# Bias rows of the first group in layer 0: sampling distances moved from VectorE to GpSimd, first clips and copies reordered, sampling passes in halves

**Profiler page.** How to read it: one execution, slowest core, us unless ns; L and a number is a source line. 1 busy time by engine, 2 the same in 40 slices (tenths; PEclk the granted TensorE clock), 3 DMA queues, 4 the chain that set the end, 5 groups by cost and what they waited for, 6 DMA issues and landing times. The chain is left out here.

```text
span 5500.0 us, 121958 instructions
## 1 busy us (share of the span) xinstructions
PE 4527.8 (82%) x43590; PEld 3486.0 (63%) x43590; DVE 3914.5 (71%) x7821; ACT 3289.1 (60%) x5832; POOL 2945.2 (54%) x2155
## 2 busy tenths in 40 slices
PE   2898989897978797951855685999997999999996
PEld 1665666565656564630422344777776999999996
DVE  4777777676777776767988948999984556656664
ACT  1766667676767676741543435566554777767774
POOL 0646455464645454632633536888882444444474
PEclk9998989898889898975877897999998999999998
DMA  4000000000000000013543421111103000000467
GB/s 156 17 33 17 33 17 27 23 23 27 18 23 26 17 18 32 18 50 89 172 132 121 133 93 41 39 50 39 49 29 145 0 0 0 0 0 0 31 53 161
DMA packets 354862, 268.55 MB, mean 49 GB/s; under 512 B 285104, under 2 KB 286384, under 8 KB 348272
## 3 DMA queue, kind: packets, MB, share of 16 engines
q1 hardware_dynamic: 351440, 258.00, 16.5%
q10 hardware_dynamic: 2976, 4.59, 0.2%
HBM read 156.27 MB, written 67.11 MB: 41 GB/s over the span
## 5 line engine op out<-in xcount | busy, mean ns | idle before, releaser
L528 POOL TENSOR_TENSOR l_probs<-l_probs,l_inv 128x1024 f32<-128x1024 f32 x256 | 497.7, 1949 | 576.9 <-DVE l_inv L937 576.9
L1988 POOL TENSOR_TENSOR l_sum<-l_sum,l_prod 128x1024 f32<-128x1024 f32 x224 | 539.0, 2406 | 111.2 <-ACT l_prod L2085 93.0
L2168 DVE SCALAR_TENSOR_TENSOR l_acc<-l_xpad,l_w,l_acc 128x1024 f32<-128x1024 f32 x448 | 574.5, 1289 | 14.8 <-ACT l_acc L2069 1.3
L773 ACT ACTIVATE l_probs<-l_probs,l_shift 128x256 f32<-128x256 f32 x1024 | 506.7, 496 | 98.0 <-DVE l_shift L922 97.5
L607 PEld LDWEIGHTS l_upper<-l_rows_T,l_hats 128*64 128x64 f32 x16384 | 510.9, 140 | 85.4 <-issue 83.6
L607 PE MATMUL l_upper<-l_rows_T,l_hats 128*64 128x64 f32 x16384 | 546.7, 226 | 1.2 <-issue 1.2
L514 POOL TENSOR_TENSOR l_hats<-l_table,l_place 128x256 f32<-128x256 f32 x256 | 218.1, 852 | 560.6 <-DVE l_place L874 375.0
L518 POOL TENSOR_TENSOR l_hats<-l_table,l_place 128x1024 f32<-128x1024 f32 x256 | 515.0, 2012 | 0.0
L904 DVE COPY l_rows_T<-l_lower 128x1024 f32<-128x1024 f32 x256 | 313.4, 1224 | 170.4 <-PE l_lower L591 170.4
L591 PE MATMUL l_lower<-l_hats,l_rpe 32*128 32x256 f32 x4096 | 309.0, 417 | 140.4 <-DVE l_hats L898 69.5
L922 DVE CUSTOM_DVE_ANT_0 l_probs<-l_lower,l_bias 128x256 f32<-128x256 f32 x1024 | 370.0, 418 | 61.1 <-PE l_lower L622 43.1
(11 more groups left out here) (331 smaller groups left out, 11463.4 us busy)
## 6 DMA issues: line engine op xcount, KB each, us to landing
stat_xs<-in_x SPq DMA_DIRECT2D x8, 2048.0 KB, 23.4
l_hats<-in_x SPq DMA_DIRECT2D x8, 2048.0 KB, 8.0
l_xraw<-in_x SPq DMA_DIRECT2D x8, 2048.0 KB, 8.7
after_layer<-l_xraw SPq DMA_DIRECT2D x64, 256.0 KB, 2.0
l_xblk<-after_layer SPq DMA_DIRECT2D x32, 512.0 KB, 4.8
l_xsum<-after_layer SPq DMA_DIRECT2D x32, 512.0 KB, 5.6
l_xres<-after_layer SPq DMA_DIRECT2D x32, 512.0 KB, 3.8
after_layer<-l_res SPq DMA_DIRECT2D x32, 512.0 KB, 4.1
```

The source lines that it names most:

```text
L528: pool.tensor_tensor(part, part, inv[:, u, cols].rearrange("c (j o) -> c j o", o=1).to_broadcast([C, 4, KEYS]), ALU.mult).then_inc(scaled_ ...
L773: act.activation(probs[:, u, m, :], probs[:, u, m, :], ACT.Exp, scale=-1.0, bias=shift[:, u, m:m + 1], accum_out=sums[:, u, m:m + 1]).then ...
L1988: pool.tensor_tensor(part33(blk), part33(blk), rows(prod33[:, j % PRODUCTS, :]), ALU.add).then_inc(added33, 1)
L2168: last = dve.scalar_tensor_tensor(acc, src, tap, acc, op0=ALU.mult, op1=ALU.add)
```

**Old kernel.**

- time, median of 3: 5495.95 us (5494.83 to 5501.83)
- profiled execution: time, span: 5501.75 us, 5500.0 us
- busy over the span: PE 82%, DVE 71%, ACT 60%, POOL 54%
- mean granted TensorE clock: 0.901
- L898 clips, L751 absolute values: one of each for each of 256 rows of keys
- L881, sampling distance: 32 instructions, median 1104 ns
- L892, product of the weights: 8 instructions, median 2564 ns

**Computes.**

```python
pos = offset + ref_points(Hk, Wk)[None]
xs = grid_sample(x.reshape(B * G, gc, H, W), pos[..., ::-1])     # "sampling"
xs = (xs * dm).reshape(B, C, 1, n)
k = conv1x1(xs, wk).reshape(B * nH, dh, n)
v = conv1x1(xs, wv).reshape(B * nH, dh, n)
attn = jnp.einsum('bcm,bcn->bmn', qf, k) * scale
disp = (qg[None, :, None, :] - pos.reshape(B * G, 1, n, 2)) * 0.5
bias = grid_sample(rpe_b, disp[..., ::-1])                       # "bias rows"
attn = jax.nn.softmax(attn + bias, axis=2)
```

**Modification.** GpSimd now computes the four sampling distances, one each behind its subtractions for rows 6 to 9. VectorE starts with the clip of row 0 alone; the clip of row 1 comes behind the first row copy. ScalarE takes the absolute values of rows 0 and 1 ahead of its first row copy instead of rows 0 to 2, then works two rows ahead instead of three until row 4, where it does rows 6 and 7 together. The sampling passes of ScalarE and VectorE are split into two halves each and placed later: |.| behind rows 7 and 9, hats behind rows 8 and 10, products behind rows 10 and 11. TensorE waits for both halves.

```diff
@@ GpSimd
+                def sampler_distance(t):
+                    pool.tensor_tensor(samplers[:, t, :].rearrange("c (k g x) -> c g k x", g=GROUPS, x=KW),
+                                       place[:, :, 0, :].rearrange("c g (k x) -> c g k x", x=KW),
+                                       table[:, T_ROW + t * KH:T_ROW + (t + 1) * KH].rearrange("c (g k x) -> c g k x", g=1, x=1).to_broadcast([C, GROUPS, KH, KW]),
+                                       ALU.subtract).then_inc(dist_ready, 1)
                 gated(pool, place_ready, b * 5 + 2)
                 for ky in range(KH):
                     subtract(0, ky)
+                    if ky == 6:
+                        gated(pool, place_ready, b * 5 + 5)
+                    if 6 <= ky < 6 + WINDOW:
+                        sampler_distance(ky - 6)
@@ TensorE
-                    pe.wait_ge(samplers_ready, b + 1)
+                    pe.wait_ge(samplers_ready, 2 * (b + 1))
@@ ScalarE
                     if n == 1:
-                        act.wait_ge(dist_ready, b * WINDOW + WINDOW)
-                        act.activation(samplers, samplers, ACT.Abs).then_inc(abs_prelude, 1)
-                    if n == 2:
-                        act.wait_ge(abs_prelude, b * 2 + 2)
+                        act.wait_ge(abs_prelude, b * 3 + 1)
                         act.activation(hat_x, hat_x, ACT.Relu, scale=-1.0, bias=one).then_inc(hats_prelude, 1)
-                    if n == 3:
-                        act.activation(samplers, samplers, ACT.Relu, scale=-1.0, bias=one).then_inc(hats_prelude, 1)
+                def sampler_abs(part):
+                    tiles = samplers[:, 2 * part:2 * part + 2, :]
+                    act.wait_ge(dist_ready, b * WINDOW + (2 * part + 2))
+                    act.activation(tiles, tiles, ACT.Abs).then_inc(abs_prelude, 1)
+                def sampler_hat(part):
+                    tiles = samplers[:, 2 * part:2 * part + 2, :]
+                    act.wait_ge(abs_prelude, b * 3 + (2 + part))
+                    act.activation(tiles, tiles, ACT.Relu, scale=-1.0, bias=one).then_inc(hats_prelude, 1)
...
                     if g == 0:
                         distance(0, 0)
                         distance(0, 1)
-                        distance(0, 2)
                     for ky in range(KH):
                         copy_rows(g, ky)
                         if ky:
                             copy_bias(g, ky - 1)
-                        if ky + 3 < KH and not (g and ky + 3 < SLOTS):
+                        if g == 0 and ky <= 4:
+                            distance(0, ky + 2)
+                        if ky + 3 < KH and not (g and ky + 3 < SLOTS) and not (g == 0 and ky < 4):
                             distance(g, ky + 3)
-                        if g == 0 and ky % 2 and ky < 8:
-                            sampling_step(ky // 2)
+                        if g == 0 and ky in (1, 5):
+                            sampling_step(ky // 5)
+                        if g == 0 and ky in (7, 9):
+                            sampler_abs((ky - 7) // 2)
+                        if g == 0 and ky in (8, 10):
+                            sampler_hat((ky - 8) // 2)
@@ VectorE
-                for t in range(2):
-                    sampler_distance(t)
-                def sampling_weights():
-                    dve.wait_ge(hats_prelude, b * 2 + 2)
-                    dve.tensor_tensor(samplers, samplers, hat_x..., ALU.mult).then_inc(samplers_ready, 1)
+                def sampling_weights(part):
+                    tiles = slice(2 * part, 2 * part + 2)
+                    dve.wait_ge(hats_prelude, b * 3 + (2 + part))
+                    dve.tensor_tensor(samplers[:, tiles, :], samplers[:, tiles, :], hat_x..., ALU.mult).then_inc(samplers_ready, 1)
...
                     if g == 0:
                         negative_hat(0, 0)
-                        sampler_distance(2)
-                        negative_hat(0, 1)
-                        sampler_distance(3)
                     for ky in range(KH):
                         copy_rows(g, ky)
                         if ky:
                             copy_bias(g, ky - 1)
+                        if g == 0 and ky == 0:
+                            negative_hat(0, 1)
                         if ky + 2 < KH and not (g and ky + 2 < SLOTS):
                             negative_hat(g, ky + 2)
-                        if g == 0 and ky == 8:
-                            sampling_weights()
+                        if g == 0 and ky in (10, 11):
+                            sampling_weights(ky - 10)
```

More of the change, by code:

```diff
@@ L877, in body @@
                 dve.wait_ge(place_ready, b * 5 + 5)
[L879 to L884, removed]
-                for t in range(2):
-                    sampler_distance(t)
-                def sampling_weights():
-                    dve.wait_ge(hats_prelude, b * 2 + 2)
-                    dve.tensor_tensor(samplers, samplers, hat_x.rearrange("c k g x -> c (k g x)").rearrange("c (t m) -> c t m", t=1).to_broadcast([C, WINDOW, 2 * KEYS]),
+                def sampling_weights(part):
+                    tiles = slice(2 * part, 2 * part + 2)
+                    dve.wait_ge(hats_prelude, b * 3 + (2 + part))
+                    dve.tensor_tensor(samplers[:, tiles, :], samplers[:, tiles, :],
+                                      hat_x.rearrange("c k g x -> c (k g x)").rearrange("c (t m) -> c t m", t=1).to_broadcast([C, 2, 2 * KEYS]),
                                       ALU.mult).then_inc(samplers_ready, 1)
```

**Outcome.** The kernel now needs 0.56% more time.

| | before | after |
|---|---|---|
| time, median | 5497.8 us (5494.83 to 5501.83) | 5529.43 us (5525.05 to 5539.66) |
| span of the profiled execution | 5500.0 us | 5528.5 us |
| mean granted TensorE clock | 0.901 | 0.907 |

The changed kernel is slower: ratio 1.0056, 95% interval [1.0043, 1.0068].

A forecast was written before the change was run, and what follows sets the result against it. TensorE was taken to set the pace in layer 0's first-group rows, every stall being lost time. Per image 4.6 us lost less 2.6 gained is 2.0, times 8 is 16 us more: 5512 us, range 5480 to 5535.

The forecast's parts named there:

- the right sign: Whole kernel: slower, by 16 us; chances 0.49 slower by over 0.2%, 0.2 within 0.2%, 0.31 faster by over 0.2%.
- The start gains about 1 us an image: Start of each image: without VectorE's distances, TensorE's second product along y should start about 1 us earlier.
- The halved passes cost 2 us instead of the 3.6 us of the whole ones: First-group rows: four half passes in ScalarE's small gaps cost TensorE some 0.5 us each, against 3.6 us together before.
- A clip behind a short lead lands in GpSimd's subtraction, late by 0.4 to 0.9 us a row: First-group rows: VectorE's clip awaits a late absolute value, meets GpSimd's 1.90 us subtraction; next product 0.4 to 0.9 us late.
- It does so in rows 2 to 4 and in part of rows 5 to 11, 4.6 us in all: First-group rows 2 to 4 and part of 5 to 11: late clips, GpSimd fuller by four distances; 4.6 us lost per image.
- fall back into step by itself after some rows: VectorE against GpSimd: lateness lasts only part of rows 5 to 11; the opposite case ends it after row 4, 5483 us.
- Nothing else stood in the sum: Per image: 4.6 us given back less 2.6 us gained, 2.0 us more; no other term.

**Why the forecast had the right sign, and half of the size.**

**The main cause.** VectorE's clip (1280 elements, 0.82 us when alone) and GpSimd's long subtraction (1.90 us) exclude each other. A clip issued 0.2 us after the subtraction began ended 0.7 us after the subtraction's end, having taken 2.39 us. The change makes seven clips in a row of every image arrive in that interval (2.06 to 2.39 us each). The held clip delays VectorE's next row copy, through it TensorE, and through TensorE GpSimd's next subtraction, so the next clip meets it again. Rows then take 3.71 or 4.04 us instead of 3.09. With nothing changed but that the subtraction is issued in two halves, the kernel took 5500.35 us instead of 5529.43, and 36 of the 40 us that the rows had lost came back. With that one edit on the old kernel with the shortened lead the time fell from 5550.44 to 5500.62 us. The Trainium skill, "SBUF — State Buffer", section "Who interferes with whom", gives the rule: VectorE in one of its two-port modes, which a `tensor_scalar` can enter, and a GpSimd instruction contend for one shared pair of ports; whoever issues first has it for the whole instruction, and the other fully blocks. The traces agree, as to the wait: 2.39 us for a held clip, and 2.48 us for a subtraction when it was GpSimd that came second. That the clip runs in such a mode is inferred from its speed alone: it passes 1280 elements in 0.82 us, where VectorE's copy of 1024 elements out of PSUM takes 1.21 us.

**What brings the clip there.** Two parts of the change together. The shorter lead of ScalarE makes VectorE wait for an absolute value that is itself behind the bias copy. The four distances on GpSimd put its next subtraction later, by up to 1.64 us each, so that a late clip still finds it running. With the lead of three rows put back the kernel took 5499.69 us and its rows 73.8 us an image, though three clips were still held. With the distances back on VectorE it took 5500.54 us. Both are level with the old kernel in time, but the second brought back only part of the loss in the rows: these still took 76.2 us an image, against 74.2 in the old kernel and 79.2 in the changed one, and the difference was made up in stretches that the edit does not touch. In the old kernel the short lead alone was enough to cost 50 us (5550.44), with, by its timeline, an undivided 1.90 us pass of ScalarE in the place of the distances. That this pass is the second part there was not tried by itself. Some 12 of those 50 us were TensorE's clock: it idled for 2.60 us at row 10 and then ran at the slower level.

Step by step, as forecast (rows of the third image; TensorE's own pace is 3.09 us a row):

- *The start gains about 1 us an image.* It gained 0.9 us at the first product along y, 1.1 us at the second and 2.0 us at the third. The step is right; by the third product its size was a little small.
- *The halved passes cost 2 us instead of the 3.6 us of the whole ones.* The cost was 2.3 us, but it lay elsewhere. ScalarE's half passes never came last: VectorE's half of each row copy ended later. VectorE, busy without a gap, had both half products (1.13 us each) on the path, where the undivided product of the old kernel had delayed no row. With the lead and the distances put back, rows 8 to 13 lost 2.6 us. And 0.4 of the 3.6 us was due to a pass of 0.71 us that the change does not halve, so the saving was less than the 1.6 us forecast: rows 3 to 13 lost 3.0 us there against 3.8 in the old kernel.
- *A clip behind a short lead lands in GpSimd's subtraction, late by 0.4 to 0.9 us a row.* The mechanism is right, and the size per row too: 0.62 or 0.95 us over 3.09.
- *It does so in rows 2 to 4 and in part of rows 5 to 11, 4.6 us in all.* This is the mis-sized term. From row 2 to row 13 the rows took 11.3 us over TensorE's own pace; without the half products that is 9.1 us, twice the forecast: 3.1 up to row 5, 5.0 from row 5 to row 11, where every clip was held, and 0.9 behind. VectorE was taken to fall back into step by itself after some rows. The traces show it do so in two ways: when a clip came 0.42 us before the long subtraction (the kernel with the distances on VectorE), or when it came 1.21 us into it and was held only to 1.36 or 1.37 us (the changed kernel after the first half product, the kernel with the lead of three rows once the distances had ended, and the old kernel with the short lead behind its undivided product). With clips 0.07 to 0.5 us behind the start, the next clip was late again. The distances, 1.05 us of work, also took 1.64 us each, since a held clip went ahead of them.
- *Nothing else stood in the sum.* But the attention of the first group, which the change leaves alone, became 1.25 us shorter an image, 10 us in all. TensorE's granted clock falls in its first 20 us, and it fell for less time after. The lines of PE in these stretches (us, PE busy, PEclk), before and then after:

```profile
786.40:796.40 10.00, 9.13 (x48) 0.62 0.00 2
796.40:806.40 10.00, 10.00 (x44) 0.50 0.01 2
806.40:816.40 10.00, 9.70 (x56) 0.86 0.00 0
```

```profile
799.30:809.30 10.00, 8.72 (x48) 0.71 0.01 2
809.30:819.30 10.00, 10.00 (x52) 0.61 0.01 2
819.30:829.30 10.00, 9.70 (x64) 1.00 0.00 0
```

  The lower of its two levels is 0.5, or 1.2 GHz. The time at that level is twice what is missing to 1.00: 20.4 us before, 13.6 us after. Before, three of the eight images had the shorter stretch already (63.8 to 64.1 us of attention against 65.6 in the other five); after, all eight have it (63.6 to 64.0). Why it falls there for a shorter time is not settled. TensorE had been less busy in the rows ahead of it (58.1 of 79.0 us against 58.7 of 74.0), but the experiments do not isolate this. The kernel with the lead of three rows, whose rows took 73 to 75 us in every image, showed 63.3 to 63.6 us of attention in its first three images and 65.7 us in the others, so the length of the rows does not decide it.

An image thus lost 5.0 us in its rows (9.1 in late and held clips and 2.3 in the half products, less the 4.3 that the old kernel had lost in these rows and the 2.0 of the start, rounded; the forecast was 4.6 and 2, less 3.6 and 1). It won 1.25 us in the attention. In eight images that is 40 lost and 10 won, and with the 2.0 us won in the rest 28.0 of the 28.5 us between the two spans. The forecast was +2.0 us an image and 5512 us; 5529.43 us was measured, inside the stated range of 5480 to 5535. That it lies inside is luck: with the rows alone it would have been about 5538 us (an estimate, 5497.8 + 40), and the 10 us of the attention, which the forecast did not have, brought it back.

**What to carry to other kernels.**

Where VectorE and GpSimd both work from SBUF in a loop, look at when each is issued and not only at how long each takes. A clip of 0.82 us took up to 2.5 us for arriving 0.1 us too late. A wait that puts the next arrival late as well need not fade out, so price it for every round of the loop until something in the trace breaks it. A longer lead over another engine did not prevent such arrivals here, but the loop got out of them sooner; shorter GpSimd instructions limited what one of them cost.

**What was unexpected in the hardware.**

- Issuing 1.90 us of GpSimd work as two instructions, with no other edit, took 50 us off one kernel of 5550 us (0.9%). In the profiled executions (5552.6 and 5496.0 us) the rows became 41.6 us shorter, the clock's share included, and the attention behind them 13.8 us. The two halves together are even longer: 2.04 us where the whole took 1.90.
- A stretch that was not changed moved by 1.25 us an image, from 65.55 to 63.58 us in the third, because TensorE was granted its full clock sooner (13.6 us at the lower level in place of 20.4). A difference between two totals may hold such a part. Cut the timeline into stretches before judging an edit by its total.
- The distance on GpSimd (512 elements, two inputs) took 1.05 us where nothing held it. An estimate from the 2.6 cycles an element at 1.2 GHz that the Trainium skill states in "GPSIMD Engine Reference", section "Elementwise — side-by-side cycle accounting", is 1.1 us, and the trace agrees for this one. For the subtraction of 1024 elements the same working gives an estimate of 2.2 us, and the trace has 1.90 us, so there the measurement decides. The timeline of GpSimd in the kernel with the lead of three rows, fourth image, first two distances, the second one held:

```profile
1017.79 1.05 POOL L533 TENSOR_TENSOR l_probs<-l_place,l_table 128x512 f32<-128x512 f32 x1
...
1021.83 1.64 POOL L533 TENSOR_TENSOR l_probs<-l_place,l_table 128x512 f32<-128x512 f32 x1
```
